# Pairwise maxima from score differences, more stack rows written in preparation, and a first down block cut by token tiles

### Which function is being tuned?

```python
def attention(query, key, value, Wq, bq, Wk, bk, Wv, bv, Wo, bo):
    q = (query @ Wq + bq).reshape(Bq, Sq, H, DK)
    k = (key @ Wk + bk).reshape(Bq, Sk, H, DK)
    v = (value @ Wv + bv).reshape(Bq, Sk, H, DK)
    scores = jnp.einsum('bqhd,bkhd->hbqk', q, k) / np.sqrt(DK)
    attn = jax.nn.softmax(scores.reshape(H * Bq, Sq, Sk), axis=0).reshape(H, Bq, Sq, Sk)
    out = jnp.einsum('hbqk,bkhd->bqhd', attn, v).reshape(Bq, Sq, H * DK)
    return out @ Wo + bo

def ffn(x, clip_x, clip_down, w_gate, w_up, w_down):
    xq = act_fake_quant(x, clip_x[0])
    gate = jnp.einsum('bsh,ih->bsi', xq, weight_fake_quant(w_gate))
    up = jnp.einsum('bsh,ih->bsi', xq, weight_fake_quant(w_up))
    h = act_fake_quant(silu(gate) * up, clip_down[0])
    return jnp.einsum('bsi,hi->bsh', h, weight_fake_quant(w_down))

x = x + tanh(g_xattn) * attention(layernorm(x), ctx, ctx, ...)
x = x + tanh(g_ffn) * ffn(layernorm(x), ...)
```

### Which lines change?

Keys are now stored with alternating sign: even heads as they are, odd heads negated (weights and bias get the sign in preparation). For three of the four key chunks, TensorE computes the difference of the scores of an even and an odd head in one matmul (64 rows of each). ScalarE evicts its relu as bf16 (`gain`). A matmul with the odd head's negated keys and one with minus the identity and `gain` then give, in one PSUM bank, minus the larger of the two scores, and VectorE keeps the minimum of these (`lowest`). For the fourth chunk both heads' scores are computed plainly, ScalarE copies them to bf16, and VectorE merges the copies of two steps at a time, by maximum for even heads and minimum for odd ones. A step is now one batch of a couple of heads: 11 matmuls of 512 columns, three ScalarE evictions (1024, 512 and 1024 columns) and three VectorE operations (512 and 1024 columns from PSUM, 1024 of bf16).

Preparation writes five rows of each stack from SBUF, and three are copied. The first couple's three tiles are all loaded at the end of preparation. The attention stage takes plus or minus the identity and a scale of either sign by the head's parity. In the down projection, the first block is rounded and clipped one token tile at a time, the product that gives `row` moves behind the first block's clips, and the last block is evicted in three parts.

```diff
-K_WRITTEN = (0, 1, 2)
-Q_WRITTEN = (0, 3, 6)
+K_PARTS = (0, 0, 1, 1, 2, 2, 0, 1)
+Q_PARTS = (0, 1, 0, 1, 0, 1, 2, 2)
+K_WRITTEN = (0, 1, 2, 3, 4)
+Q_WRITTEN = (0, 1, 2, 3, 6)
 WRITES = len(K_WRITTEN)
-K_COPIED = (((3, 6), (0, 3)), ((6, 8), (0, 2)))
-Q_COPIED = (((1, 8, 3), (0, 7, 3)), ((2, 6, 3), (0, 4, 3)))
-K_MAX_ROWS = ((0, 2), (0, 2))
-Q_MAX_ROWS = ((0, 1), (0, 1), (3, 1), (3, 1))
+K_COPIED = ((5, 4, 1), (6, 0, 1), (7, 2, 1))
+Q_COPIED = ((4, 0, 2), (7, 6, 1))
 
 
 def row_copies(is_q, c):
@@ -53,16 +53,16 @@
 
 STACK_COPIES = (row_copies(0, 0) + row_copies(1, 0) + row_copies(0, 1) + row_copies(0, 2) + row_copies(0, 3)
                 + row_copies(1, 1) + row_copies(1, 2) + row_copies(1, 3))
-COPIES_OF_COUPLE = (2, 2, 3, 2, 3, 2, 2, 0)
+COPIES_A_COUPLE = 3
...
+def load_couple(sp, p, k_stack, q_stack, mixed, odd, both, loaded):
+
+
+    def rows(stack, h, chunks=NC):
+        return stack[0:chunks, h, 0:HALF, :].rearrange("c p x -> p c x")
+
+    sp.dma_start(mixed[0:HALF], rows(k_stack, 2 * p)).then_inc(loaded, 16)
+    sp.dma_start(mixed[HALF:P, 0:NC - 1], rows(k_stack, 2 * p + 1, NC - 1)).then_inc(loaded, 16)
+    for j in range(2):
+        sp.dma_start(both[j * HALF:(j + 1) * HALF], rows(q_stack, 2 * p + j)).then_inc(loaded, 16)
+    sp.dma_start(odd[HALF:P], rows(k_stack, 2 * p + 1)).then_inc(loaded, 16)
...
-                            sp.wait_ge(s["transposed"], TR * (NC - 1))
-                            load_pair(sp, 0, k_stack, q_stack, keep["k_first"], None, keep["q_first"],
-                                      keep["first_loaded"])
+                            sp.wait_ge(s["transposed"], TR * NC)
+                            load_couple(sp, 0, k_stack, q_stack, keep["k_first"], keep["k_odd_first"],
+                                        keep["q_first"], keep["first_loaded"])
                         sp.wait_ge(s["part2_ready"], 2 * (u + 1))
                         sp.wait_ge(s["part3_ready"], 2 * (u + 1))
-                        stack, written = ((k_stack, K_WRITTEN), (q_stack, Q_WRITTEN))[m]
+                        stack, plan, written = ((k_stack, K_PARTS, K_WRITTEN), (q_stack, Q_PARTS, Q_WRITTEN))[m]
                         h0 = dc * (H // DC)
-                        for part, r in enumerate(written):
+                        for r in written:
                             sp.dma_start(stack[c, h0:h0 + H // DC, r * DK:(r + 1) * DK, :].rearrange("h d x -> d h x"),
-                                         parts[:, u % GB, part, :]).then_inc(stacked[u % GB], 16)
+                                         parts[:, u % GB, plan[r], :]).then_inc(stacked[u % GB], 16)
...
+                def permute(w_p, w_s, loaded, signs):
                     act.wait_ge(s[loaded], 16)
-                    nc.scalar.activation(w_p[:].rearrange("p c (e d h) -> p (c e) d h", e=DC, d=DK),
-                                         w_s[:].rearrange("p c (e h d) -> p (c e) d h", e=DC, d=DK),
-                                         ACT.Copy).then_inc(s["w_permuted"], 1)
-
-                permute(wk_p, wk_s, "wk_loaded")
+                    step = len(signs)
+                    for j, value in enumerate(signs):
...
+                nc.vector.tensor_reduce(sign[:, 0:1], ident[:, 1:P:2], AX.X, ALU.max).then_inc(s["sign_set"], 1)
+                dve.wait_ge(s["sign_set"], 1)
+                nc.vector.tensor_scalar(sign[:, 1:2], sign[:, 0:1], -2.0, 1.0, ALU.mult, ALU.add
+                                        ).then_inc(s["sign_set"], 1)
                 dve.wait_ge(s["b_loaded"], 16 * 2 * DC)
+                dve.wait_ge(s["sign_set"], 2)
+                nc.vector.tensor_scalar(bk_s[:], bk_s[:], sign[:, 1:2], None, ALU.mult).then_inc(s["bias_signed"], 1)
...
+        k_mixed = [keep["k_first"], head_tile("k_mixed1")]
+        k_odd = [keep["k_odd_first"], head_tile("k_odd1")]
+        q_pair = [keep["q_first"], head_tile("q_pair1")]
+        gain = es.enter_context(nc.sbuf_tensor("gain", [P, RING, MIXED, S], BF16))
+        copies = es.enter_context(nc.sbuf_tensor("copies", [P, RING, 2, 2, S], BF16))
+        last = es.enter_context(nc.sbuf_tensor("last", [P, 2, 2, S], BF16))
+        folds = es.enter_context(nc.sbuf_tensor("folds", [P, 2, S], BF16))
         spare = es.enter_context(nc.sbuf_tensor("spare_exp", [P, 1], F32))
-        high = es.enter_context(nc.sbuf_tensor("high", [P, NC, LANES * S], BF16))
-        ps = es.enter_context(nc.psum_tensor("ps_max", [P, NC, LANES * S], F32))
-        even_loaded, odd_loaded = ([sem(f"{n}{i}") for i in range(2)] for n in ("even_loaded", "odd_loaded"))
-        scored, copied, direct, updated, tiles_zeroed, folded = (
-            sem(n) for n in ("max_scored", "max_copied", "max_direct", "max_updated", "tiles_zeroed", "max_folded"))
+        ps_x = es.enter_context(nc.psum_tensor("ps_x", [P, MIXED, S], F32))
+        ps_y = es.enter_context(nc.psum_tensor("ps_y", [P, MIXED, S], F32))
+        ps_c = es.enter_context(nc.psum_tensor("ps_c", [P, 2, S], F32))
...
-                        sp.wait_ge(scored, 2 * (p - 1) * UNITS)
+
+                        sp.wait_ge(y_scored, MIXED * B * (p - 1))
                     if p:
-                        load_pair(sp, p, k_stack, q_stack, k_even[p % 2], None, q_both[p % 2], even_loaded[p % 2])
-                    load_pair(sp, p, k_stack, q_stack, None, k_odd[p % 2], None, odd_loaded[p % 2])
-                    first = sum(COPIES_OF_COUPLE[:p])
-                    for what in STACK_COPIES[first:first + COPIES_OF_COUPLE[p]]:
-                        copy_rows(sp, k_stack, q_stack, what, keep["k_copied"], keep["q_copied"])
...
+                def queries(g):
+                    return q_pair[g // B % 2].rearrange("p c (b q) -> p c b q", q=P)[:, :, g % B, :]
+
+                def keys(tile, g, kc):
+                    return tile[g // B % 2][:, kc, g % B * P:(g % B + 1) * P]
+
+                def differences(g):
+                    p = g // B
+                    if g % B == 0:
+                        pe.wait_ge(loaded[p % 2], 16 * COUPLE_PIECES * (p // 2 + 1))
+                    if g == B:
+                        pe.wait_ge(tiles_zeroed, 2)
+                    for kc in range(MIXED):
+                        if g:
+                            pe.wait_ge(gained, 2 * (g - 1) + (2 if kc == MIXED - 1 else 1))
+                        nc.tensor.matmul(ps_x[:, kc, :], keys(k_mixed, g, kc), queries(g), start=True, stop=True
+                                         ).then_inc(x_scored, 1)
+
+                def plain(g):
+
+                    if g:
+                        pe.wait_ge(c_copied, g)
+                    for j, tile in enumerate((k_mixed, k_odd)):
+                        last_mm = nc.tensor.matmul(ps_c[:, j, :], keys(tile, g, MIXED), queries(g), start=True, stop=True)
+                    last_mm.then_inc(c_scored, 1)
+
+                def smaller(g):
+
+                    for kc in range(MIXED):
+                        if g:
+                            pe.wait_ge(y_merged, 2 * (g - 1) + (1 if kc == 0 else 2))
+                        nc.tensor.matmul(ps_y[:, kc, :], keys(k_odd, g, kc), queries(g), start=True, stop=False)
+                        pe.wait_ge(gained, 2 * g + (2 if kc == MIXED - 1 else 1))
+                        nc.tensor.matmul(ps_y[:, kc, :], minus[:], gain[:, g % RING, kc, :], start=False, stop=True
+                                         ).then_inc(y_scored, 1)
+
+                for g in range(GROUPS):
+                    differences(g)
+                    plain(g)
+                    if g:
+                        smaller(g - 1)
+                smaller(GROUPS - 1)
...
-                    if g > RING:
-                        act.wait_ge(updated, g - RING)
-                    for kc in range(COPIED):
-                        act.wait_ge(scored, g * NC + (kc + 1))
-                        dst = copies[:, g % RING, kc, :] if g else high[:, kc, :]
-                        nc.scalar.activation(dst, ps[:, kc, :], ACT.Copy).then_inc(copied, 1)
+                for g in range(GROUPS):
+                    if g >= RING:
+                        act.wait_ge(y_scored, MIXED * (g - RING + 1))
+                    for k0, k1 in ((0, MIXED - 1), (MIXED - 1, MIXED)):
+                        act.wait_ge(x_scored, MIXED * g + k1)
+                        nc.scalar.activation(gain[:, g % RING, k0:k1, :], ps_x[:, k0:k1, :], ACT.Relu
+                                             ).then_inc(gained, 1)
+                    act.wait_ge(c_scored, g + 1)
+                    if g % 2 == 0 and g // 2 > RING:
+                        act.wait_ge(c_merged, 2 * (g // 2 - RING))
+                    dst = copies[:, g // 2 % RING, :, g % 2, :] if g >= 2 else last[:, :, g, :]
+                    nc.scalar.activation(dst, ps_c[:], ACT.Copy).then_inc(c_copied, 1)
...
+                def merge(m, j):
+
+                    if j == 0:
+                        dve.wait_ge(c_copied, 2 * m + 2)
```

(150 more changed lines are left out.)

99 lines of the change are left out of this document (32 added, 67 removed).

### What does the profiler show before the change?

The page is one execution under the profiler, slowest core; times in us unless marked ns, Lnnn a source line. Parts: engine busy times, 40 slices in busy tenths (PEclk is TensorE's granted clock), DMA queues, the critical chain, the costliest instruction groups (busy, mean ns, idle before and its releaser), DMA issues. The chain is left out here.

```text
span 842.4 us, 19948 instructions
## 1 busy us (share of the span) xinstructions
PE 736.4 (87%) x8129; PEld 445.6 (53%) x8151; DVE 756.8 (90%) x739; ACT 678.5 (81%) x1090; POOL 463.9 (55%) x206
## 2 busy tenths in 40 slices
PE   8898897787777769999999999999999999569977
PEld 6564371212122225677766767777677777434344
DVE  4799638999999979999999999999999996949957
ACT  3455449899999979899998999999999933859873
POOL 1343454000000011999999999999999995424500
PEclk9999999999999989999999999999999999979989
DMA  9773589999988637668877786868867794000014
GB/s 295 239 243 113 152 187 243 273 268 283 262 190 202 219 102 242 177 199 281 261 196 210 247 285 210 228 203 282 252 196 214 250 323 140 2 2 1 1 51 150
DMA packets 94987, 165.88 MB, mean 197 GB/s; under 512 B 10160, under 2 KB 37552, under 8 KB 94384
## 3 DMA queue, kind: packets, MB, share of 16 engines
q1 hardware_dynamic: 94896, 164.60, 67.1%
HBM read 142.81 MB, written 42.73 MB: 220 GB/s over the span
## 5 line engine op out<-in xcount | busy, mean ns | idle before, releaser
L1030 POOL TENSOR_TENSOR e<-e,recip 128x2048 f32<-128x2048 f32 (+2 forms) x113 | 361.3, 3236 | 20.9 <-DVE recip L1063 20.8
L980 ACT ACTIVATE e<-psY 128x512 f32<-128x512 f32 x512 | 296.0, 647 | 29.7 <-PE psY L912 24.0
L1050 DVE TENSOR_REDUCE partial<-e 128x128 f32<-128x4096 f32 (+1 forms) x80 | 279.4, 3559 | 6.0 <-ACT e L980 6.0
L912 PE MATMUL psY<-arena 128*128 128x128 bf16 x2048 | 199.8, 220 | 1.3 <-DMA arena<-k_stack 1.2
L912 PEld LDWEIGHTS psY<-arena 128*128 128x128 bf16 x2048 | 148.6, 98 | 74.5 <-issue 25.1
L707 ACT ACTIVATE copies<-ps_max 128x1024 bf16<-128x1024 f32 x189 | 175.5, 1082 | 2.1 <-PE ps_max L686 2.1
L908 PE MATMUL psY<-shift,minus 128*128 128x512 bf16 x396 | 152.2, 384 | 11.2 <-PEq L641 5.5
L723 DVE TENSOR_TENSOR high<-copies,high 128x3072 bf16<-128x3072 bf16 x63 | 109.9, 1745 | 0.4 <-ACT copies L707 0.4
L1019 POOL MEMSET ones_w<- 96x128 bf16 x1 | 0.2, 206 | 174.7 <-POOLq L641 174.7
L718 DVE TENSOR_TENSOR high<-ps_max,high 128x1024 bf16<-128x1024 f32 x63 | 76.4, 1213 | 3.5 <-PE ps_max L686 3.5
L929 PE MATMUL psX<-e,arena 128*32 128x128 f32 x2048 | 75.7, 287 | 3.4 <-issue 1.4
(11 more groups left out here) (171 smaller groups left out, 1000.7 us busy)
## 6 DMA issues: line engine op xcount, KB each, us to landing
arena<-k_stack SPq DMA_DIRECT2D x264, 256.0 KB, 3.4
arena<-q_stack SPq DMA_DIRECT2D x64, 256.0 KB, 4.3
arena<-in_x_dram SPq DMA_DIRECT2D x8, 1024.0 KB, 10.0
k_stack<-parts SPq DMA_DIRECT2D x24, 256.0 KB, 3.1
q_stack<-parts SPq DMA_DIRECT2D x24, 256.0 KB, 3.1
k_stack<-k_stack SPq DMA_DIRECT2D x4, 1536.0 KB, 20.4
q_stack<-q_stack SPq DMA_DIRECT2D x4, 1536.0 KB, 15.3
arena<-in_ctx_dram SPq DMA_DIRECT2D x4, 1024.0 KB, 5.9
```

The lines of the kernel that those rows point to most:

```text
L912: last = nc.tensor.matmul(bank[:, j * P:(j + 1) * P], ks[:, i % KRING, b * P:(b + 1) * P], qs[:, h, b * P:(b + 1) * P], start=False, stop= ...
L980: nc.scalar.activation(e_at(p, half * HB, (half + 1) * HB).rearrange("p q z i -> p z q i"), ps[n % SCORES][:].rearrange("p (z q i) -> p z ...
L1030: nc.gpsimd.tensor_tensor(part, part, by_pairs(recip[:, r % 2, :], share), ALU.mult).then_inc(pool_scaled, 1)
L1050: nc.vector.tensor_reduce(partial[:, :, k, :], e[:, t:t + n].rearrange("p t q z i -> p q i t z"), AX.XY, ALU.add).then_inc(sum_done, 1)
```

### How long did it take before?

| | |
|---|---|
| time, median of 3 | 843.44 us |
| profiled execution | 844.21 us, span 842.4 us |
| granted TensorE clock, mean | 0.978 of full |
| PE busy | 736.4 us (87%) |
| DVE busy | 756.8 us (90%) |
| ACT busy | 678.5 us (81%) |
| POOL busy | 463.9 us (55%) |
| DMA | 165.88 MB, mean 197 GB/s |

### Did it help?

The edit saved 1.6% of the run time.

The new kernel takes 829.14 us (median of 4), the kernel before 842.76 us in the same comparison: ratio 0.984, 95% interval 0.981 to 0.987, a gain of 1.6%. Three of the four executions of the kernel before took 842.04 to 843.44 us, the fourth 1755.95 us, which the ratio leaves out. The profiled execution has a span of 827.7 us, against 842.4 before: 14.7 us less.

What follows compares the result with a forecast made beforehand. The prediction took VectorE and ScalarE to bound the old maxima stage, three near-level engines and single-buffered loops the new. 843.4 - 18 (maxima) + 4 (preparation) - 4 (down projection) gave about 826 us, range 814 to 842.

Steps and rivals of the forecast that it cites:

- The old stage was held by VectorE and ScalarE: Maxima stage before the change: VectorE and ScalarE both full, 2.80 us a group, 64 groups in about 179 us.
- The new step, 2.52 us from three engines near 2.4 and loops between them: Maxima stage: ScalarE 2.45, VectorE 2.35, TensorE 2.4 us a step; with two single-buffered loops, 2.52 us.
- The maxima stage, 18 us less: Maxima stage: 64 steps of 2.52 us take 161 us, 18 less than about 179.
- Preparation, 4 us more: Preparation: 8 MB of added writes fill most of the free DMA share; waits and small sign work add 4 us.
- The five rows as a cost only: Preparation: two more 256 KB writes for each of 16 groups, counted within the added 4 us, with no gain elsewhere.
- The down projection, 4 us less: Down stage: first block starts about 2.5 us sooner; split last block and moved product give 1.5 more.
- Attention keeps its work: Attention stage: its work stays the same, so no term for it enters the sum.
- The strongest way to the other side: TensorE's in-order waits stretch a maxima step to 3.1 us, writes delay preparation 8 us: about 867 us; slower had chance 0.06.

### Why the prediction held, and which of its steps were off

The kernel went from 842.8 to 829.1 us, ratio 0.984 (0.981 to 0.987). The prediction was 826 us, 814 to 842; the gain forecast was 17 us, the measured one is 14, so the outcome that it held likeliest, faster by over 2% (chance 0.50), did not come, and that within 2% (0.44) did. The main cause of the outcome is the maxima stage: its 64 steps went from 2.80 to 2.466 us, and the stretch from its first matmul to the attention's first is 20.3 us shorter. Preparation took back 7.9 us of it, and the down projection gave 3.4. That the sum came within 3 us is in part luck: preparation was missed by 3.9 us one way, the maxima stage by 2.3 the other.

- **The old stage was held by VectorE and ScalarE.** Right: ScalarE's ten copies in 9.42 us and VectorE's two merges, 2.80 us from start to start, left no idle time, while TensorE was busy 133 of 177 us. The new form moves work to TensorE, whose busy time from 123 to 280 us is 151 of 157 us.
- **The new step, 2.52 us from three engines near 2.4 and loops between them.** Nearly right: 2.466. ScalarE alone needs 2.36 us, not 2.45: with one of the eleven matmuls left out, ScalarE and VectorE were both busy 20.00 of 20 us and the step was 2.357 us. The mis-sized term is its eviction of 512 columns, taken as 0.57 us; with the one of 1024 columns ahead of it, it took 1.39 to 1.42 us from start to start, which leaves about 0.47. Halving the fourth chunk's copy on ScalarE gave 2.379 us, with VectorE full. So the three are level at about 2.36. The remaining 0.1 us is a loop: ScalarE's copy of the fourth chunk, ten matmuls of TensorE, two more evictions and the next copy but one take 4.93 us, which is two steps of 2.466. Less work on either engine shortened the step. That one 0.215 us matmul counts for half, 0.11 us, fits the loop, but is not proved, since ScalarE's own limit lies at the same 2.36 us.
- **The maxima stage, 18 us less.** Measured 20.3: the step was 0.05 us shorter than taken, 3 us over 64 steps, and the stage's ends took about 1 us of that.
- **Preparation, 4 us more.** This is the step that was most off in size: 7.9 us. The prediction set 8 MB of further writes against the free DMA share of the whole stage and gave the waits and the sign work 4 us together. Two waits showed. The part buffers came free late, 7.5 us of ScalarE waiting for writes, and the last matmuls of preparation started 3.1 us later; and then all engines stood still for 5.5 us instead of 0.7. Four kernels tell the two causes apart:

  | kernel | last matmuls of preparation, us | standstill, us | first maxima matmul, us |
  |---|---|---|---|
  | before (3 rows written, first load 1.5 MB) | 123.56 | 0.73 | 124.96 |
  | before, with 5 rows written | 123.71 | 2.66 | 127.05 |
  | new, with 3 rows written (first load 2.4 MB) | 119.30 | 4.45 | 124.43 |
  | new (5 rows written) | 126.69 | 5.46 | 132.84 |

  The fuller first load, which the prediction counted only as two pieces more, goes with 3 to 4 us of standstill; the rows add 1 to 2 us to it and move the last matmuls by 7.4 us in the new kernel, though by 0.15 only in the old. With three rows written the new preparation ends its last matmuls 4.3 us sooner than the old, and no run shows why. The clock may have a part as well: TensorE was granted 1.00, 1.00 and 0.94 of full speed from 30 to 60, 60 to 90 and 90 to 118 us before, and 0.94 in all three now. By these shares up to 3.6 us of full speed are missing (an estimate: 0.06 of 30 us, twice); what reached the end of the stage was not separated. The order of the last writes and the first load didn't matter: with the last group's writes issued ahead of the first load, the first maxima matmul moved from 132.84 to 132.20 us and the kernel took 829.4 us.
- **The five rows as a cost only.** The prediction gave them no gain at all, and that was the larger omission. With the old stacks (three rows written, five copied, tiles loaded in more pieces) under the new maxima the kernel took 838.7 us, ratio 0.992 (0.989 to 0.996), 9 us more than with the new ones, although it started the maxima 8.4 us sooner: the DMA share stood near 1.0 in the shorter stage, against 0.83, and TensorE waited 6.5 and 11.9 us for tiles in two traces. The copies and the number of pieces changed together, so which of them slows the loads is open. Under the old maxima the five rows alone made the kernel slower, 847.5 us, ratio 1.005 (1.003 to 1.008). Where the time goes is not shown, as its trace is of the fastest execution (843.8 us): the maxima started 2.1 us later, but the old stage had lost 2.6 us to a late load, no longer did, and the attention began at 310.40 us in both kernels. By the times, the part pays only together with the shorter stage.
- **The down projection, 4 us less.** The prediction had the first block 2.5 us sooner and 1.5 us from the split last block and the moved product. Measured 3.4: from the end of the reciprocal (of the scale of the activations, just ahead of the down projection) to the end of the kernel 36.2 instead of 39.6 us, and 39.8 with the old feed-forward part put back. The total with the old part, 831.1 us, is too near to tell by itself. The sum was near, its parts were not. The first down matmul started 3.05 us after the reciprocal's end instead of 4.64, for 1.6 of the 2.5 us: its operand was ready 1.84 us after that end, but six matmuls that stand ahead of it on TensorE ran at 1.2 GHz (granted clock 0.50) until it started. Another 1.4 us, which the prediction didn't have, came with the clock: the first three token tiles took 2.92 us at a granted clock of 0.87, where they had taken 4.33 us at 0.53, behind an idle time of 1.73 us on TensorE. The same tiles took 4.34 us with the old part put back. That leaves 0.4 us for the rest, the split last block among it.
- **Attention keeps its work.** Right: the stretch from its first matmul to the end of the reciprocal was 493.5 us, 1.1 more than before, and the seven traces with the new attention code range from 492.8 to 495.8 us, so that 1.1 us is no more than two executions differ by.
- **The strongest way to the other side**, a step of 3.1 us through in-order waits, did not come: TensorE's waits for the copy were 0.3 to 0.5 us and overlapped with ScalarE's work. The delay of preparation by 8 us that went with it did, 7.9.

### What carries over to other kernels?

When a stage is shortened on its engines, the DMA traffic that ran hidden under it has less time too: recount it against the new length, since a transfer moved out of the stage can be a loss by itself and a gain together with the change. A single-buffered slot that passes from one engine to another and back makes a loop, and once the engines are level, the loop can set the step: follow it in the timeline from one use of the slot to the use that depends on it, and divide its length by the number of steps that it spans (here 4.93 us by two). At a boundary, count the bytes that must land before the next stage starts; here reordering them only renamed the wait. When work starts sooner behind an idle time, look at the granted clock of its first microseconds too: here that gave 1.4 us, nearly as much as the sooner start.

### What did the runs show that was not expected?

- With the old stacks under the new maxima the same program took 830.1 to 845.9 us in ten executions. The fastest of them and an eleventh (839.7 us) have traces, with spans of 828.2 and 837.9 us: the 61 steps of the maxima stage took 158.5 and 167.6 us, so 9.1 of the 9.7 us between them lie there. The DMA moved 260 and 250 GB/s from 123 to 280 us at a share of 0.98 and 1.01. Whether a full DMA makes the times vary is not shown: thirteen executions of the kernel before, in the same comparison, spread over 839.6 to 849.5 us, and the new kernel ran only four times (827.0 to 830.9).
- In the slower of these two traces three waits for tiles cost TensorE 11.9 us, and the 61 steps were 17.2 us longer than in the new kernel. In the 20 us stretch with one of the waits the granted clock was 0.83, in the ones before and after it 1.00; how much of the rest the clock makes up was not measured.
